# A Fourier mixer on eight cores: the next image's A spread from the last steps of B-C-D into E and F, its first chunks of B between E and F, and other PSUM banks shared

### Which function is being tuned?

```python
xs = jnp.fft.rfft2(xf32, axes=(1, 2)).reshape(B, H, Wm, NUM_HEADS, BLOCK)   # 8 heads of 96 channels
xr, xi = jnp.real(xs), jnp.imag(xs)
o1r = relu(einsum('bxyhi,hio->bxyho', xr, w1[0]) - einsum(..., xi, w1[1]) + b1[0])
o1i = relu(einsum('bxyhi,hio->bxyho', xi, w1[0]) + einsum(..., xr, w1[1]) + b1[1])
o2r = einsum('bxyho,hoi->bxyhi', o1r, w2[0]) - einsum(..., o1i, w2[1]) + b2[0]
o2i = einsum('bxyho,hoi->bxyhi', o1i, w2[0]) + einsum(..., o1r, w2[1]) + b2[1]
out_c = softshrink(o2r, 0.01) + 1j * softshrink(o2i, 0.01)
out = jnp.fft.irfft2(out_c.reshape(B, H, Wm, C), s=(H, W), axes=(1, 2)) + x
```

### Which lines change?

The next image's A no longer runs three groups behind E. Its groups 0 to 3 stand in the last three steps of B-C-D, groups 4 and 5 ahead of E, and group 6 + s in step s of E and F, so that the last stands in step 17. B's chunks 0, 1 and 2 of the next image stand in steps 20, 21 and 23, and the pipeline's steps -3 and -2 of ScalarE and VectorE with them in steps 21 and 22. For that E takes C's banks (4, 5), F takes D's (6, 7) and has two instead of three, and A takes B's four banks instead of three of others. C keeps banks 4 and 5 for all chunks, where its last two chunks had taken B's. The two u tiles, before four in memory shared with operands, have memory of their own. The sums of magnitudes end at step 10 instead of 12 and the scale is found at step 11 instead of 13.

```diff
@@ -47,8 +47,8 @@
     PIECES = [(sum(sizes[:i]), m) for sizes in [[GC] * (GROUPS - 3) + [3, 1, 2, 2, 2, 1, 1]] for i, m in enumerate(sizes)]
     NP = len(PIECES)
     FIRST_BANKS = 7
-    E_BANKS, F_BANKS, A_BANKS, U_TILES = 2, 3, 3, 4
-    F_BEHIND, A_BEHIND = 2, 3
+    E_BANKS, F_BANKS, A_BANKS, U_TILES = 2, 2, 4, 2
+    F_BEHIND = 2
     CK = 4
     assert HALF % CK == 0
     DK = 2
...
@@ -57,7 +57,7 @@
     SUMS = 2 * LOADS
     SL = C // SUMS
-    SUM_STEPS = [0, 1, 2, 3, 4, 5, 5, 6, 7, 7, 8, 9, 9, 10, 11, 12]
+    SUM_STEPS = [0, 1, 2, 2, 3, 4, 4, 5, 6, 6, 7, 8, 8, 9, 10, 10]
     assert len(SUM_STEPS) == SUMS
     assert CL % GC == 0
...
@@ -78,8 +78,13 @@
     G_STEP = 2
+    A_STEPS = {NCH - 3: [0], NCH - 2: [1], NCH - 1: [2, 3]}
+    A_LAST = [4, 5]
+    A_LEAD = sum(map(len, A_STEPS.values())) + len(A_LAST)
+    B_SLOTS = {GROUPS - 4: 0, GROUPS - 3: 1, GROUPS - 1: 2}
+    HEAD_SLOTS = {GROUPS - 3: -3, GROUPS - 2: -2}
     RING = 6
-    SUMMED = 13
+    SUMMED = 11
     WEIGHTS = 4
     TABLES = 6
     FILLS = 10
...
@@ -108,21 +113,22 @@
         ring = sb("ring", [P, RING, GC, H])
         y = sb("y", [P, P, C])
         z = sb("z", [P, C * P])
-        room = sb("room", [P, 4 * CK * P])
+        first_x = sb("first_x", [P, 2 * CK * P])
+        operands = sb("operands", [P, 4, CK * P], F16)
+        us = sb("us", [P, U_TILES, GC, H])
         high = [sb(f"high{i}", [P, 2, CK * P], F32R) for i in range(2)]
         rest = [sb(f"rest{i}", [P, 2, CK * P], F32R) for i in range(2)]
-        operands = room[:, 2 * CK * P:].bitcast(F16).rearrange("p (i k) -> p i k", k=CK * P)
         t1_high, t1_rest = [operands[:, i, :] for i in (0, 1)], [operands[:, i, :] for i in (2, 3)]
-        us = [room[:, i * CK * P:(i + 1) * CK * P].rearrange("p (c h) -> p c h", c=GC) for i in range(4)]
+        us = [us[:, i] for i in range(U_TILES)]
         real_z = sb("real_z", [P, 2, 2, C])
         second_x = sb("second_x", [P, 2 * CK * P])
         t2_high = sb("t2_high", [P, 2, CK * P], F16)
         t2_high = [t2_high[:, i, :] for i in range(2)]
-        xs = [t[0:C].rearrange("c (r k m) -> c r k m", r=2, m=P) for t in (room[:, 0:2 * CK * P], second_x[:])]
-        magnitude = sb("magnitude", [P, SL * H], F16)
+        xs = [t[0:C].rearrange("c (r k m) -> c r k m", r=2, m=P) for t in (first_x[:], second_x[:])]
+        magnitude = us[0].rearrange("p c h -> p (c h)").bitcast(F16)[:, 0:SL * H]
         t2_rest = [sb(f"t2_rest{i}", [P, CK * P], F16) for i in range(2)]
         w1_high = sb("w1_high", [C + 1, 2, 2 * P], F32R)
...
@@ -178,8 +184,8 @@
         b_bank = [psum[:, i, :] for i in range(4)]
         c_bank = [psum[:, 4 + i, :] for i in range(2)]
         d_bank = [psum[:, 6 + i, :] for i in range(2)]
-        e_bank = b_bank[0:2]
-        f_bank = d_bank + b_bank[2:3]
+        e_bank = c_bank
+        f_bank = d_bank
         assert BANKS_OF[SUMMED][0][0] % 2 == 0
         l1_sums = d_bank[0][:, 2 * DK * C:2 * DK * C + SUMS]
         w1_sums, b1_sums = c_bank[1][:, 0:2 * P], c_bank[0][:, 0:2 * P]
...
@@ -259,14 +265,10 @@
             return n == 0 and g < FIRST_BANKS
-        def o_banks(k):
-            return c_bank if k < NCH - 2 else b_bank[2 * (k % 2):2 * (k % 2) + 2]
         def a_banks(n):
-            return c_bank + b_bank[3:4] if n else c_bank + b_bank + d_bank[1:2]
+            return b_bank[2:4] + b_bank[0:2] if n else c_bank + b_bank + d_bank[1:2]
         def a_bank(n, g):
             return a_banks(n)[g % len(a_banks(n))]
...
@@ -392,6 +394,12 @@
         def _(pe):
             def stage_a(n, g):
                 c0, m = PIECES[g]
+                if n and g < A_BANKS:
+                    pe.wait_ge(combined, n * NCH if g >= 2 else n * NCH - 1)
+                if n and g == 0:
+                    pe.wait_ge(fx_ready, n + 1)
                 if g >= len(a_banks(n)):
                     pe.wait_ge(y_ready, n * NP + g - len(a_banks(n)) + 1)
...
@@ -424,6 +432,12 @@
                     pe.wait_ge(summed_vector, 1)
                 nc.tensor.matmul(l1_sums, ones[:], sums[:], start=True, stop=True).then_inc(l1_ready, 1)
+            def first_transform(n, group):
+                if n < IMAGES:
+                    for g in pieces_of(group):
+                        stage_a(n, g)
             def stage_b(n, k):
                 if k == 0:
...
@@ -452,15 +466,15 @@
                 if k == 0:
                     pe.wait_ge(bias_row, n + 1)
-                if k >= NCH - 2:
-                    pe.wait_ge(combined, n * NCH + k + 1)
-                elif k:
+                if k:
                     pe.wait_ge(o_ready, n * NCH + k)
+                elif n:
+                    pe.wait_ge(u_ready, n * GROUPS)
                 m = len(CHUNKS[k])
                 hi, lo = high[k % 2], rest[k % 2]
-                for t, o in enumerate(o_banks(k)):
+                for t, o in enumerate(c_bank):
                     cols = slice(t * P, (t + 1) * P)
                     terms = [(w1_high[:, 0, cols], hi[0:C + 1, 0, 0:m * P]),
                              (w1_rest[:, 0, cols], hi[0:C + 1, 0, 0:m * P]),
...
@@ -561,32 +575,26 @@
                     pe.wait_ge(w2_ready, 1)
                     pe.wait_ge(tables_in, 16 * TABLES)
                 for k in range(-3, NCH):
-                    if k + 3 < NCH:
+                    if k + 3 < NCH and (k >= 0 or n == 0):
                         stage_b(n, k + 3)
+                    for group in A_STEPS.get(k, []):
+                        first_transform(n + 1, group)
                     if k == 1:
                         merge_real(n)
                     if 0 <= k + 1 < NCH:
                         stage_c(n, k + 1)
                     if k >= 0:
                         stage_d(n, k)
-                if n + 1 < IMAGES:
-                    pe.wait_ge(fx_ready, n + 2)
+                for group in A_LAST:
+                    first_transform(n + 1, group)
                 for s in range(GROUPS + F_BEHIND):
                     if s < GROUPS:
                         stage_e(n, s)
-                    if s == GROUPS and n + 1 < IMAGES:
-                        for g in pieces_of(GROUPS - A_BEHIND):
-                            stage_a(n + 1, g)
                     if s >= F_BEHIND:
                         stage_f(n, s - F_BEHIND)
-                    if A_BEHIND <= s < GROUPS and n + 1 < IMAGES:
-                        for g in pieces_of(s - A_BEHIND):
-                            stage_a(n + 1, g)
-                if n + 1 < IMAGES:
-                    for q in range(GROUPS - A_BEHIND + 1, GROUPS):
-                        for g in pieces_of(q):
-                            stage_a(n + 1, g)
+                    first_transform(n + 1, A_LEAD + s)
+                    if s in B_SLOTS and n + 1 < IMAGES:
+                        stage_b(n + 1, B_SLOTS[s])
         @block.scalar
         def _(act):
...
@@ -705,6 +713,33 @@
                     act.wait_ge(f_done, n * GROUPS + g - U_TILES + 1)
                 nc.scalar.activation(us[g % U_TILES].rearrange("p c h -> p (c h)"), e_bank[g % E_BANKS],
                                      ACT.Copy).then_inc(u_ready, 1)
+            def split_group(n, group):
+                if n < IMAGES:
+                    for g in pieces_of(group):
+                        split_y(n, g)
+            def step(n, k):
+                if 0 <= k + 2 < NCH:
+                    split_x(n, k + 2)
+                if k == 1:
+                    copy_merged(n)
+                if 0 <= k + 1 < NCH:
+                    relu(n, k + 1)
+                if k == 0:
+                    shrink_above(n, 0)
+                if k + 3 < NCH:
+                    copy_b(n, k + 3)
+                for group in A_STEPS.get(k, []):
+                    split_group(n + 1, group)
+                if k >= 1:
+                    shrink_above(n, k)
+                for q in range(SUMS):
+                    if SUM_STEPS[q] == k and n + 1 < IMAGES:
+                        sum_x(n + 1, q)
             for dst, src in ((b2_rows[O_ROW:O_ROW + 1, :], b2), (b2_rows[96:97, :], b2)):
                 act.dma_start(dst, src).then_inc(w_in, 16)
...
@@ -723,31 +758,17 @@
                         split_y(n, g)
                         if g == NP // 2:
                             bias_rows(n)
-                for k in range(-3, NCH):
-                    if 0 <= k + 2 < NCH:
-                        split_x(n, k + 2)
-                    if k == 1:
-                        copy_merged(n)
-                    if 0 <= k + 1 < NCH:
-                        relu(n, k + 1)
-                    if k == 0:
-                        shrink_above(n, 0)
-                    if k + 3 < NCH:
-                        copy_b(n, k + 3)
-                    if k >= 1:
-                        shrink_above(n, k)
-                    for q in range(SUMS):
-                        if SUM_STEPS[q] == k and n + 1 < IMAGES:
-                            sum_x(n + 1, q)
```

(75 more changed lines are left out.)

### Where does the old version spend its time?

The page is one execution under the profiler, slowest core; times in us unless marked ns, Lnnn a source line. Parts: engine busy times, 40 slices in busy tenths (PEclk is TensorE's granted clock), DMA queues, the critical chain, the costliest instruction groups (busy, mean ns, idle before and its releaser), DMA issues.

```text
span 745.8 us, 14214 instructions; the slowest of 8 cores (737.5 to 745.8 us)
## 1 busy us (share of the span) xinstructions
PE 688.3 (92%) x5624; PEld 625.0 (84%) x5624; DVE 487.8 (65%) x1129; ACT 443.2 (59%) x785; POOL 152.0 (20%) x134
## 2 busy tenths in 40 slices
PE   1798999998999899998999899998999899998984
PEld 0598888988999788887999788887999788887973
DVE  0486655574687666676787766676787666666755
ACT  2786666764344578875454578875454566665320
POOL 2002444320000244440000244440000154440000
PEclk9977888888899899999999999999999899999997
DMA  7972000001556750000666850000566300000567
GB/s 218 280 232 81 1 1 1 2 1 41 162 178 201 225 198 2 1 1 2 180 202 196 237 204 2 1 2 1 167 200 202 111 2 1 1 2 1 171 211 226
DMA packets 33576, 77.31 MB, mean 104 GB/s; under 512 B 4099, under 2 KB 4741, under 8 KB 33510
## 3 DMA queue, kind: packets, MB, share of 16 engines
q1 hardware_dynamic: 33506, 76.40, 33.9%
q10 hardware_dynamic: 4, 0.00, 0.0%
HBM read 51.22 MB, written 25.17 MB: 102 GB/s over the span
## 4 chain that ended last, share of the span: by engine, by line
PE 82%; DMA 8%; DVE 5%; ACT 3%; SPq 1%; issue 1%; DVEq 0%; ACTq 0%
PE banks L472 26%; PE banks L500 15%; PE banks L403 10%; PE banks L526 10%; DMA out<-ring 4%; PE banks L540 4%; PE banks L442 4%; PE banks L541 4%; PE banks L444 4%; PE banks L443 4%; DMA tile<-x 3%; DVE y L821 2%; DMA ring<-x 1%; DVE ring L925 1%; ACT y L599 1%
## 5 line engine op out<-in xcount | busy, mean ns | idle before, releaser
L380 POOL TENSOR_TENSOR rest<-room,high 96x512 fp32r<-96x512 f32 (+1 forms) x64 | 78.4, 1242 | 433.0 <-ACT high L666 321.2
L500 PE MATMUL banks<-w_t_high,room 128*128 128x192 f16 x520 | 116.7, 254 | 2.4 <-DVE z L911 2.4
L599 ACT ACTIVATE y<-banks 128x512 f16<-128x512 f32 (+2 forms) x112 | 65.0, 620 | 85.1 <-PE banks L403 84.5
L472 PE MATMUL banks<-high,w_high 97*128 97x512 f32 (+5 forms) x272 | 113.5, 418 | 0.0
L526 PE MATMUL banks<-gh,z 128*128 128x128 f32 x768 | 103.8, 281 | 5.9 <-DVE z L911 5.9
L472 PE MATMUL banks<-high,w_rest 97*128 97x512 f32 (+5 forms) x272 | 107.1, 395 | 0.0
L442 PE MATMUL banks<-fh_high,y 128*128 128x128 f16 (+1 forms) x512 | 99.9, 233 | 7.7 <-DVE y L821 7.7
L403 PEld LDWEIGHTS banks<-fx_scaled,tile 128*128 128x128 f32 x712 | 96.8, 203 | 12.1 <-DVE y L821 4.6
L403 PE MATMUL banks<-fx_scaled,tile 128*128 128x128 f32 x712 | 98.7, 289 | 7.2 <-DVE y L821 7.2
L526 PEld LDWEIGHTS banks<-gh,z 128*128 128x128 f32 x768 | 98.0, 197 | 8.0 <-issue 6.7
L899 DVE SCALAR_TENSOR_TENSOR room<-banks,room 128x512 f16<-128x512 f32 (+2 forms) x68 | 45.3, 666 | 86.6 <-ACT room L685 86.3
(11 more groups left out here) (126 smaller groups left out, 1323.5 us busy)
## 6 DMA issues: line engine op xcount, KB each, us to landing
tile<-x SPq DMA_DIRECT2D x32, 768.0 KB, 13.9
ring<-x SPq DMA_DIRECT2D x96, 256.0 KB, 3.9
out<-ring SPq DMA_DIRECT2D x96, 256.0 KB, 2.8
z<-w SPq DMA_DIRECT2D x1, 194.0 KB
z<-w SPq DMA_DIRECT2D x1, 192.0 KB
gw<-g_w SPq DMA_DIRECT2D x1, 128.0 KB, 17.7
mir<-mirror SPq DMA_DIRECT2D x1, 128.0 KB, 15.7
fx<-f_x SPq DMA_DIRECT2D x1, 64.0 KB, 10.9
```

The source lines that it names most:

```text
L380: nc.gpsimd.tensor_tensor(rest[k % 2][0:C, part, 0:m * P], xs[k % 2][:, part, 0:m, :].rearrange("c k m -> c (k m)"), high[k % 2][0:C, part ...
L472: last = nc.tensor.matmul(o[:, 0:m * P], w, v, start=q == 0, stop=q == len(terms) - 1)
L500: last = nc.tensor.matmul(o[:, i], v[:, modes], w[:].rearrange("p (r c) -> p r c", r=2), start=q == 0, stop=q == len(terms) - 1)
```

### How long did it take before?

| what | value |
|---|---|
| median of three runs | 745.38 us |
| profiled execution, its own time | 747.64 us |
| its span, slowest of 8 cores (the others from 737.5) | 745.8 us |
| TensorE busy | 688.3 us (92%) |
| VectorE, ScalarE, GpSimd busy | 487.8, 443.2, 152.0 us |
| chain that ended last, TensorE's share | 82% |
| mean granted clock of dies 0 and 1 | 0.938, 0.944 |

### Did it help?

New time over old: 0.9915, so faster.

| | before | after |
|---|---|---|
| median | 745.38 us | 739.27 us (four runs, 737.45 to 740.05) |
| ratio after to before | | 0.9915, interval 0.9892 to 0.9938 |
| span of the profiled execution by core | 737.5 to 745.8 us | 724.5 to 738.3 us |
| mean granted clock of dies 0 and 1 | 0.938, 0.944 | 0.949, 0.945 |
| TensorE busy, slowest core | 688.3 us | 686.0 us |

The kernel is 0.9% faster (6 us), against the 18 us that were forecast. Four slow executions are left out of every comparison: 766.44 us of the kernel before here, and 822.12, 779.42 and 803.80 us among the experiments, where the cores of one die ran at a lower granted clock. The fastest core's span is 13.0 us shorter than the fastest of before, the slowest core's only 7.5 us, and the metric is the slowest.

What follows compares the result with a forecast made beforehand. TensorE, busy 92% of the span, was taken to bound the kernel, losing time at stage boundaries. 745.4 - 8 - 7 - 5 + 3 = 728 us, put at 727 because moved work may hide smaller waits; range 718 to 740.

Steps and rivals of the forecast that it cites:

- Idle time from A to B: Before B's first matmul, which needs the last y: TensorE idles 3.0 us at each of three boundaries, 8 us expected back.
- Clock from A to B: After that idle time the granted clock falls to 0.67 and 0.65: 8.5 us over three boundaries, 7 us expected back.
- D to E: E waits for the last z; two groups of A now fill it at three images: 6.1 us idle, 5 counted.
- Two F banks and two u tiles: In steps without A and in the last image, less slack for VectorE's adds may cost 2 us.
- The strongest way to the other side: Two F banks tie TensorE to VectorE's adds: 0.3 us per step, 29 us, giving 754 us; slower by over 2%: 0.06.
- C's last two chunks wait: In C, the last two chunks wait for the earlier chunk's rest, costing 1 us.
- the earlier sums keep ScalarE no denser than its densest steps of before: On ScalarE, sums of magnitudes moved earlier were claimed to make no step denser than before; no cost was counted.
- The new costs: Over the whole kernel, 3 us: 2 us for fewer F banks and u tiles, 1 us for C; no matmul added.
- The gains: At the boundaries A to B and D to E: 8, 7 and 5 us, 20 us gained.

### Why was the prediction wrong?

The forecast was 727 us (718 to 740) from 745.4 us, and 739.3 us was measured: 6 us of gain, a third of the 18 forecast. The direction was right and the size was not.

**The main cause of the small gain is a load that lands too late for ScalarE.** ScalarE sums the magnitudes of the next image's x inside B-C-D, the first sum at step 0. Before the change the load of that x was issued 11.9 us ahead of the sum and ScalarE did not wait. After it, ScalarE came to the sum 2.2 us behind the issue, the load took 8.8 us to land, and ScalarE stood 6.7 us, and 8.4 us at the next image, on the slowest core.

The lead shrank from both ends. ScalarE came 4.5 us earlier (253.8 instead of 258.3 us), as idle time and slow clock ahead of step 0 were gone. And SyncE issued the load 5.2 us later (251.6 instead of 246.4 us): the adds of F's last three steps, now without A, end 1.45 us apart, while the stores behind them were issued 2.1 us apart, as SyncE waited 10.7 us for older stores to land before it refilled the ring (0.4 us before the change), and the load stands behind them in SyncE's order. An estimate from these numbers: the earlier arrival alone would have left 8.8 - 7.4 = 1.4 us of waiting, the later issue alone 8.8 - 6.7 = 2.1 us. No experiment parts the two.

In ScalarE's timeline the copy that D waits for runs only behind the sum, so TensorE waited 8.6 us in two waits for that copy, and the clock fell to 0.50, its 1.2 GHz level. (The Trainium skill, TensorE: Matmul & The Clock Gate, section "Architectural detail: the array is 16× 32×32, not 1× 128×128", calls ScalarE's queue strictly first in, first out; the trace agrees: while the sum waited 6.68 us, nothing of ScalarE ran.) With nothing altered but the steps of the sums (the first at step 2), the kernel took 724.85 us instead of 739.27; with two of the loads issued in the steps of E and F instead, 727.47 us. In the kernel before the same late sums gave a ratio of 0.9999.

Point by point, measured in the kernel with the sums begun at step 2, where that wait is gone:

- *Idle time from A to B, 8 us of 9.0 to come back.* Right, and a little low: TensorE's waits for the last y, 1.9 and 1.1 us at each of the three boundaries, are all gone, 9.0 us. The 0.84 + 0.13 = 0.97 us that the windows from 240 to 252 us still show are another wait, F's for VectorE's adds (1.0 us), and count with the banks below.
- *Clock from A to B, 7 us of 8.5.* Right, and a little low: the granted clock is 1.00 in every window there, where it was 0.67 and 0.65, so all 8.5 us came back.
- *D to E, 5 us of 6.1.* Right, and low: the windows from 165 to 180 us, from 340 to 360 us and from 500 to 520 us have no idle time, so the 6.1 us of the three boundaries came back whole.
- *Two F banks and two u tiles, 2 us.* Right: F's waits for the adds went from 5.6 to 8.2 us, 2.6 us more. In the kernel before, these two cuts alone gave a ratio of 0.9991. The strongest way to the other side, 0.3 us in each step, did not come about.
- *C's last two chunks wait, 1 us.* None is among TensorE's waits with late sums.
- *The failed step: "the earlier sums keep ScalarE no denser than its densest steps of before".* As to density it may stand, but density was the wrong question. A sum also waits for a load, and what had to be read was when the load is issued and lands against when ScalarE comes to it. The new costs, put at 3 us, lacked this one, and it measures 13.0 us by the ratios and 14.4 us by the times.

Without that cost the sum was good: by the terms as measured it is 745.4 - 9.0 - 8.5 - 6.1 + 2.6 = 724.4 us. With the late sums 724.85 us were measured, or 745.38 x 0.9740 = 726.0 us by the ratio, against the 727 forecast. The gains had been put at 20 us and measure 23.6 us on the slowest core.

An explanation tried on the way was wrong too: that B's three chunks, moved between E and F, had brought step 0 to the load. With those chunks back behind F the kernel took 736.7 us and ScalarE still stood 6.1 us. A's lead alone uses up most of the slack.

### What carries over to other kernels?

Idle time that is removed from the bottleneck engine is also slack of every transfer that runs beneath it: before forecasting its return, list the loads issued in that stretch, take the time from issue to first use of each, and subtract the idle time and the clock that will go. Then ask what stands ahead of the load in the order of the engine that issues it, as here stores and refills that did not keep pace with shorter steps and made the load 5.2 us late. An engine that works in order hands a single early wait to all that stands behind it, so work that is not urgent but needs a load belongs behind the load's landing, here two steps later in a list. Read all cores: the spans lay 14 us apart after the change, where they had lain 8 us apart, nearly in the order of each core's wait for its load. That made the load the first suspect, which two experiments then confirmed.

### What was not expected of the hardware?

- The granted clock of 0.81 from 66 to about 200 us, in every window of the kernel before, isn't the kernel's: in a later series of runs, the same kernel but for its late sums was granted 1.00 from 66 to 200 us, and the kernel before took 721.5 us instead of 745.4. The Trainium skill, TensorE: Matmul & The Clock Gate, section "Seeing it yourself", tells of a peak-current limiter that takes a die to 13/16 of the clock once three of its cores run dense matmuls and holds it while the load lasts. The level of 0.81 agrees. That it is held doesn't: in the first series it was given back at about 210 us with TensorE busy throughout (0.82 from 205 to 210 us, 1.00 from 210 to 215 us, 5.00 of 5.00 us busy in both), and in the later series it isn't seen there at all.
- The first load of 768 KB took 8.8 us from issue to landing on core 2 (chain of waits) while the DMA engines were 66 to 100% busy (windows from 252 to 264 us) and all cores ran the same program. Over the cores ScalarE's two or more waits for these loads add up to 9.1 to 18.2 us.
- The granted clock fell to 0.50 behind a wait of 3.4 us on TensorE, and in the window at 268 to 272 us it was back at 0.97: from 260 to 272 us the three windows lose 4 x 0.32 + 4 x 0.50 + 4 x 0.03 = 3.4 us of clock, as much as the wait itself. On core 5 D's waits are 7.9 us longer than on core 0, and the span is 13.7 us longer.
- Loads issued earlier are not free either: with them the kernel took 727.5 us against 724.9 with late sums, and SyncE, which waits for stores to land before it refills the ring, has a gap from 240.34 to 245.95 us behind the first of them.
